# First layer: one tap of the 3x3 moved from PE to DVE in an image's first tile; scan: an unbroken rotation of the PSUM slots in a loop of three turns

## The edit

In the first tile of each image PE makes one tap of the 3x3 and DVE five; in the other tiles it stays at two and four. The waits that count DVE's steps follow from a table of steps per group. In the scan the slot of a group is its number modulo 3 throughout. So that this number is known when the program is built, the loop's body holds three turns (96 groups), three turns stand ahead of it, and it makes 15 passes.

```diff
@@ -366,8 +366,14 @@
         Q = NT * NCH
         GT = (NCH + 1) // 2
         G = NT * GT
-        TAPS_DVE = 9 - TAPS_PE - TAPS_ACT
-        STEPS = TAPS_DVE + 1
+        by_pe = [1] + [TAPS_PE] * (NT - 1)
+        steps = [9 - by_pe[g // GT] - TAPS_ACT + 1 for g in range(G)]
+        STEPS = sum(steps)
+
+        def taps_before(b, g):
+
+            return b * STEPS + (sum(steps[:g]) if g >= 0 else -sum(steps[g:])) + AHEAD
+
         BEHIND = 4
...
@@ -460,10 +466,10 @@
                             pe.wait_ge(grid_ready, after(b * Q + u - BEHIND + (c < NCH - 1)))
                             pe.wait_ge(h2_ready, room(b * G + t * GT + c // 2, 2))
                             for cc in range(c - c % 2, c + 1):
-                                for k in range(TAPS_PE):
+                                for k in range(by_pe[t]):
                                     r0 = 8 * cc + k // 3
                                     mm = pe.matmul(psD[:, cc % 4, :, 0:W], diag[:, t, k], grid[:, (t + s * NT) % 2, r0:r0 + 8, k % 3:k % 3 + W],
-                                                   start=k == 0, stop=k == TAPS_PE - 1)
+                                                   start=k == 0, stop=k == by_pe[t] - 1)
                                 mm.then_inc(dw_psum, 1)
...
@@ -525,7 +531,7 @@
             def norm2(b, s, unit):
                 t, lo, nc_, g = unit
                 n = HT[t][1]
-                act.wait_ge(dw_tap, (b * G + g + 1) * STEPS + AHEAD)
+                act.wait_ge(dw_tap, taps_before(b, g + 1))
...
-                        for n, k in enumerate(range(TAPS_PE, TAPS_PE + TAPS_DVE)):
+                        for n, k in enumerate(range(by_pe[t], 9 - TAPS_ACT)):
                             if n:
-                                v.wait_ge(dw_tap, after(q * STEPS + n - 1))
+                                v.wait_ge(dw_tap, taps_before(b, t * GT + lo // 2) + n)
                             r0 = 8 * lo + k // 3
                             v.scalar_tensor_tensor(a, grid[:, (t + s * NT) % 2, r0:r0 + 8 * nc_, k % 3:k % 3 + W], wdw[:, t, k:k + 1], a,
                                                    ALU.mult, ALU.add).then_inc(dw_tap, 1)
...
@@ -1307,25 +1313,25 @@
         y_rows = y_dram.rearrange("b j p l -> (b j) p l")
 
         G = S // 4
-        PG = 2 * G
+        PG = 6 * G
         FIRST, BY_POOL, SECOND, THIRD = range(4)
-        turn_of = [g % 3 for g in range(PG - 1)] + [2]
-
-        def slot(g, role):
-
-            return (turn_of[g % PG] + {FIRST: 0, BY_POOL: 2, SECOND: 1, THIRD: 0}[role]) % 3
-
-        def freed_by(g, at):
+        assert PG % 3 == 0
+
+        def slot(w, role):
+
+            return (w + {FIRST: 0, BY_POOL: 2, SECOND: 1, THIRD: 0}[role]) % 3
+
+        def freed_by(w, at):
 
             for back in range(0 if at == THIRD else 1, 4):
                 for role in (THIRD, SECOND, BY_POOL, FIRST):
-                    if (back > 0 or role < at) and slot(g - back, role) == (slot(g, SECOND) if at == -1 else slot(g, at)):
+                    if (back > 0 or role < at) and slot(w - back, role) == (slot(w, SECOND) if at == -1 else slot(w, at)):
                         return 4 * back - role
             raise AssertionError
 
-        def freed(k, d, g, at):
-
-            return after((2 * k + d) * S + 4 * g - freed_by(d * G + g, at))
+        def freed(k, d, g, w, at):
+
+            return after((2 * k + d) * S + 4 * g - freed_by(w, at))
 
         def multiplied(k, d, g, role):
...
@@ -1338,7 +1344,7 @@
         def by_groups(eng, group, lag):
 
 
-            def turn(k):
+            def turn(k, j):
                 for d in range(2):
                     for g in range(G):
                         def earlier(step, back, d=d, g=g):
@@ -1347,12 +1353,14 @@
                                 step(k, d, i)
                             elif d == 1:
                                 step(k, 0, S + i)
-                            elif not isinstance(k, int):
+                            elif not isinstance(k, int) or k > 0:
                                 step(k - 1, 1, S + i)
-                        group(k, d, g, earlier)
-            turn(0)
-            with eng.Fori(1, T) as k:
-                turn(k)
+                        group(k, d, g, (2 * j + d) * G + g, earlier)
+            for j in range(3):
+                turn(j, j)
+            with eng.Fori(1, B) as b:
+                for j in range(3):
+                    turn(3 * b + j, j)
             for step in lag:
                 step(T - 1, 1)
...
@@ -1430,20 +1438,20 @@
                     mm = pe.matmul(psY[:, lo:hi], ident[:], hc[:, i % CR, lo:hi], start=n == 0 and d == 0, stop=n == NS - 1)
                 mm.then_inc(hc_used, 1)
 
-            def group(k, d, g, earlier):
+            def group(k, d, g, w, earlier):
                 if g == 0:
                     pe.wait_ge(loaded[d], landed(k, LOADS))
-                pe.wait_ge(h_ready, freed(k, d, g, -1))
-                replicate_b(k, d, g, BY_POOL, slot(d * G + g, SECOND))
+                pe.wait_ge(h_ready, freed(k, d, g, w, -1))
+                replicate_b(k, d, g, BY_POOL, slot(w, SECOND))
                 earlier(add_up, 5)
-                pe.wait_ge(h_ready, freed(k, d, g, FIRST))
-                replicate_b(k, d, g, FIRST, slot(d * G + g, FIRST))
+                pe.wait_ge(h_ready, freed(k, d, g, w, FIRST))
+                replicate_b(k, d, g, FIRST, slot(w, FIRST))
                 pe.wait_ge(bsb_ready, after(copied(k, d, g)))
-                replicate_b(k, d, g, SECOND, slot(d * G + g, SECOND))
+                replicate_b(k, d, g, SECOND, slot(w, SECOND))
                 earlier(add_up, 4)
                 earlier(add_up, 3)
-                pe.wait_ge(h_ready, freed(k, d, g, THIRD))
-                replicate_b(k, d, g, THIRD, slot(d * G + g, THIRD))
+                pe.wait_ge(h_ready, freed(k, d, g, w, THIRD))
+                replicate_b(k, d, g, THIRD, slot(w, THIRD))
                 earlier(add_up, 2)
```

More of the change, by code:

```diff
@@ L516, in scaled_taps @@
                     if n == 0:
-                        act.wait_ge(dw_tap, (q - 1) * STEPS + AHEAD)
+                        act.wait_ge(dw_tap, taps_before(b, g - 1))
                     else:
@@ L567, in masked @@
                 if c == 0:
-                    pool.wait_ge(dw_tap, (b * G + t * GT - GT) * STEPS + AHEAD)
+                    pool.wait_ge(dw_tap, taps_before(b, t * GT - GT))
                 pool.wait_ge(up_ready, after(b * Q + u))
@@ L703, in image @@
                         v.wait_ge(tap_added, (q + 1) * (TAPS_ACT - 1) + AHEAD)
-                        v.wait_ge(dw_tap, after(q * STEPS + TAPS_DVE - 1))
+                        v.wait_ge(dw_tap, taps_before(b, t * GT + lo // 2) + 9 - by_pe[t] - TAPS_ACT)
                         v.tensor_tensor(a, tap_sum[:, (t * GT + lo // 2) % 2, 0:8 * nc_], a, ALU.add).then_inc(dw_tap, 1)
@@ L1460, in _, with copy_b, decay @@
                 act.sem_inc(stored[c], 16)
-            def copy_b(k, d, g):
+            def copy_b(k, d, g, w):
                 act.wait_ge(b_ready, after(4 * copied(k, d, g)))
                 act.wait_ge(h_ready, room((2 * k + d) * S + 4 * g + BY_POOL, 4))
-                act.activation(bsb[:], psB[:, slot(d * G + g, SECOND), 0:SC], ACT.Copy).then_inc(bsb_ready, 1)
-            def decay(k, d, g, role):
+                act.activation(bsb[:], psB[:, slot(w, SECOND), 0:SC], ACT.Copy).then_inc(bsb_ready, 1)
+            def decay(k, d, g, w, role):
                 i = 4 * g + role
@@ L1471, in decay @@
                 if role == BY_POOL:
-                    act.wait_ge(h_ready, freed(k, d, g, BY_POOL))
-                    out = psB[:, slot(d * G + g, BY_POOL), 0:SC]
+                    act.wait_ge(h_ready, freed(k, d, g, w, BY_POOL))
+                    out = psB[:, slot(w, BY_POOL), 0:SC]
                 else:
@@ L1495, in store, with group @@
                 act.dma_start(y_rows[k, :, t0:t0 + SC], y[:, t0:t0 + SC]).then_inc(stored[NSC - 1 - c], 16)
-            def group(k, d, g, earlier):
+            def group(k, d, g, w, earlier):
                 if g == 0:
                     act.wait_ge(loaded[d], landed(k, LOADS))
-                copy_b(k, d, g)
+                copy_b(k, d, g, w)
                 earlier(keep, 5)
-                decay(k, d, g, FIRST)
-                decay(k, d, g, BY_POOL)
-                decay(k, d, g, SECOND)
+                decay(k, d, g, w, FIRST)
+                decay(k, d, g, w, BY_POOL)
+                decay(k, d, g, w, SECOND)
                 earlier(store, 5)
-                decay(k, d, g, THIRD)
+                decay(k, d, g, w, THIRD)
             def rest(k, d):
@@ L1516, in _, with times_b @@
             dve.sem_inc(h_ready, AHEAD)
-            def times_b(k, d, g, role):
+            def times_b(k, d, g, w, role):
                 i = 4 * g + role
@@ L1521, in times_b, with scan @@
```

(15 more changed lines are left out.)

## The program it belongs to

```python
# layer 0, HID = 576 channels inside
h = relu(_bn(_conv1x1(x, w_pw1), bn1_g, bn1_b, bn1_m, bn1_v)) * mask_dilate
h = h * vector[:, :, None, None]
h = relu(_bn(_dwconv3x3(h, w_dw), bnd_g, bnd_b, bnd_m, bnd_v)) * mask
h = h * vector[:, :, None, None]
h = _bn(_conv1x1(h, w_pw2), bn2_g, bn2_b, bn2_m, bn2_v) * mask
return x + h
...
# layer 1, over L = 3136 positions, in 4 directions of 192 channels, N = 16 states each
def step(h, inp):
    x_t, dt_t, B_t, C_t = inp
    dA = jnp.exp(dt_t[..., None] * A)
    h = dA * h + (dt_t * x_t)[..., None] * B_t[:, :, None, :]
    return (h, jnp.einsum('bkdn,bkn->bkd', h, C_t))
```

## The kernel as it stood

| | |
|---|---|
| time, median of 3 | 27289.27 us (27255.41 to 27307.91) |
| the profiled execution | 27266.85 us, span 27265.0 us |
| busy in the span | PE 20807.1, DVE 22117.0, ACT 13770.4, POOL 16455.0 us |
| scan: the scans on DVE (L1542) | 6215.9 + 2090.1 + 2004.7 us, 1823, 1814 and 1766 ns each |
| scan: products by u on DVE (L1523) | 4263.0 us, 953 ns each |
| scan: DMA engines in its slices | busy for eight tenths or more, 190 to 200 GB/s in most slices |
| first layer: a tap on PE (L465), one chunk | 639 ns |
| first layer: a tap on DVE (L701), mean over group sizes | 1038 ns |

### Its profile

One profiled execution on the slowest core, in us unless ns is written; L12 is line 12 of the kernel. 1 busy time (PEld: TensorE's weight loads), 2 busy tenths in 40 slices (PEclk: granted clock), 3 DMA queues, 4 the chain that ended last, 5 costly groups with the idle time before them and its releaser, 6 DMA issues. The chain is left out here.

```text
span 27265.0 us, 288925 instructions
## 1 busy us (share of the span) xinstructions
PE 20807.1 (76%) x70907; PEld 10424.8 (38%) x70907; DVE 22117.0 (81%) x21752; ACT 13770.4 (51%) x17463; POOL 16455.0 (60%) x9444
## 2 busy tenths in 40 slices
PE   6888898776777777777777777777777368978888
PEld 2333343222333333333333333333333123575575
DVE  7777503888999999999999999999999763466676
ACT  4555514885444444444444444444444245545556
POOL 5666100006999999999999999999999420002003
PEclk9888999888999999999999999999999789987988
DMA  1000545778888888888888888888888893345435
GB/s 40 15 15 14 122 104 140 235 233 212 196 197 197 194 197 196 195 197 197 192 197 197 194 198 197 193 197 197 194 198 197 222 241 85 98 94 84 112 79 89
DMA packets 2000470, 4328.84 MB, mean 159 GB/s; under 512 B 654263, under 2 KB 927447, under 8 KB 1945722
## 3 DMA queue, kind: packets, MB, share of 16 engines
q1 hardware_dynamic: 1962586, 4162.02, 67.5%
q10 hardware_dynamic: 36096, 147.74, 1.7%
HBM read 3507.55 MB, written 801.75 MB: 158 GB/s over the span
## 5 line engine op out<-in xcount | busy, mean ns | idle before, releaser
L1573 POOL TENSOR_TENSOR scan_c_then_hc<-scan_h,scan_c_then_hc 128x784 f32<-128x784 f32 x6144 | 11221.3, 1849 | 701.9 <-DVE scan_h L1542 697.1
L1430 PE MATMUL scan_psY<-scan_c_then_hc,scan_ident 128*128 128x512 f32 (+1 forms) x24576 | 8988.2, 498 | 0.7 <-POOL scan_c_then_hc L1573 0.7
L1477 ACT ACTIVATE scan_da<-scan_dt,scan_at 128x784 f32<-128x784 f32 x4608 | 4345.4, 943 | 3959.2 <-DVE scan_h L1542 3959.2
L1542 DVE TENSOR_TENSOR_SCAN scan_h<-scan_da,scan_h,scan_psB 128x784 f32<-128x784 f32 x3456 | 6215.9, 1823 | 0.0
L1417 PE MATMUL scan_psB<-scan_brow,scan_sel 96*128 96x512 bf16 (+1 forms) x12288 | 2906.4, 339 | 3964.9 <-DVE scan_h L1542 3613.5
L1430 PEld LDWEIGHTS scan_psY<-scan_c_then_hc,scan_ident 128*128 128x128 f32 x24576 | 4394.7, 192 | 3695.8 <-issue 3050.6
L1565 POOL TENSOR_TENSOR scan_b_then_db<-scan_u,scan_b_then_db 128x784 f32<-128x784 f32 x1536 | 2847.6, 1854 | 4005.7 <-ACT scan_b_then_db L1465 4005.7
L1523 DVE TENSOR_TENSOR scan_psB<-scan_u,scan_psB 128x784 f32<-128x784 f32 x4608 | 4263.0, 953 | 477.6 <-PE scan_psB L1417 477.5
L1417 PEld LDWEIGHTS scan_psB<-scan_brow,scan_sel 96*128 96x128 bf16 x12288 | 850.9, 99 | 6004.7 <-DVE scan_h L1542 5366.3
L1465 ACT ACTIVATE scan_b_then_db<-scan_psB 128x784 f32<-128x784 f32 x1536 | 1266.1, 824 | 2747.1 <-PE scan_psB L1417 2747.1
L2428 POOL TENSOR_TENSOR output_tiny<-output_bq 128x1 f32<-128x1 f32 x224 | 95.0, 424 | 4209.2 <-DVE output_h L2480 4209.2
(11 more groups left out here) (251 smaller groups left out, 27037.5 us busy)
## 6 DMA issues: line engine op xcount, KB each, us to landing
scan_c_then_hc<-bc_rows SPq DMA_DIRECT2D x3072, 784.0 KB, 9.0
scan_dt<-dt SPq DMA_DIRECT2D x384, 392.0 KB
scan_u<-u SPq DMA_DIRECT2D x384, 392.0 KB
dt<-dt_dt SPq DMA_DIRECT2D x96, 896.0 KB, 4.2
u<-dt_u SPq DMA_DIRECT2D x96, 896.0 KB, 5.9
spectrum_y<-first_step SPq DMA_DIRECT2D x64, 1218.0 KB
y<-scan_y ACTq DMA_DIRECT2D x192, 392.0 KB, 8.3
scan_brow<-b_rows SPq DMA_DIRECT2D x384, 147.0 KB
```

Of the source, the lines that this page charges most:

```text
L1430: mm = pe.matmul(psY[:, lo:hi], ident[:], hc[:, i % CR, lo:hi], start=n == 0 and d == 0, stop=n == NS - 1)
L1477: act.activation(out, dt[d][:, t0:t0 + SC], ACT.Exp, bias=0.0, scale=at[d][:, n:n + 1]).then_inc(da_ready, 1)
L1542: dve.tensor_tensor_scan(h[:, n, way], decay[:, way], db[:, way], 0.0 if c == 0 else h[:, n, last:last + 1], ALU.mult, ALU.add).then_inc(h ...
L1573: pool.tensor_tensor(c, h[:, n], c, ALU.mult).then_inc(hc_ready, 1)
```

## Measured

New time over old: 0.9847, so faster.

The changed kernel takes 26864.28 us (median of 3 runs, 26837.5 to 26896.49) against 27289.27 us: the ratio is 0.9847, 95% interval 0.9824 to 0.987, or 425 us less. The forecast was 26908 us, in a range of 26840 to 26990 us.

A forecast was written before the change was run, and what follows sets the result against it. DVE was taken to set the scan's pace, and PE the pace at the start of first-layer images. From 27289 us, -366 us (scan) and -15 us (first layer) gave 26908 us, range 26840 to 26990 us.

The forecast's parts named there:

- The count of the waits: Scan: 94 DVE waits for rows of B are 48 slot breaks and 46 loop jumps; 14 jumps stay after the change.
- Both should reach the end, since DVE has no other slack: Scan: savings from removed breaks (-177 us) and 32 removed jumps (-189 us) both shorten the whole program.
- The strongest rival: Scan: DMA engines can't bring rows of C faster, scan keeps its length, DVE's added taps show: 27357 us.
- The size, -366 us for the scan: Scan: 48 breaks of 3.68 us go (-177 us) and 32 jumps of 5.91 us go (-189 us).
- The jump as a cost of PE: Scan loop's jump back: PE stands still 6.0 us for nothing the profile shows, and DVE loses 5.91 us.
- The milder miss: Scan: the pause belongs to a turn's end, not the jump; 189 us stay, time 27097 us; chance one in ten.
- The first layer, -15 us: First layer, first tile: one PE tap fewer per group leaves a gain of about 1 us per image over 16 images.

## Review

### Why the prediction was right, and where it missed

**The main cause: DVE, which set the pace of the scan, lost its waits at 48 slot breaks and 32 loop jumps.** The measured outcome is -425 us, and the scan stage alone is 397 us shorter (15112 to 14716 us). With only the scan changed the kernel took 26868 us, 421 us less than before, against 26864 us for the whole change. With the loop lengthened but the breaks kept the stage lost 184 us; taking out the breaks as well brought it to 404 us. The starts of DVE's groups in the trace give the prices, free of how the ends are recorded: an ordinary group takes 9.60 us; before, the step to the 32nd group took 13.50 us on average, a break of 3.9 us, and the step over a jump 15.52 us, a jump of 5.9 us. 48 x 3.9 + 46 x 5.9 = 459 us were lost before; after, 14 x 4.9 = 68 us.

**The count of the waits: right.** The prediction read 94 waits as 48 breaks and 46 jumps from their number and two timeline places, and said that 14 jumps would stay. Exactly 14 waits stayed beside the start of the stage.

**"Both should reach the end, since DVE has no other slack": right.** The ordinary group takes 9.60 us before and after (9.36 us where the scans carry no start), so nothing was given back.

**The strongest rival, that the DMA engines can't bring the rows of C faster: did not happen.** POOL's wait ahead of its products with C stayed put down to DVE's scans (697.1 us before, 715.1 us after), and the page shows about 201 GB/s in the scan's slices where it showed about 196.

**The size, -366 us for the scan: too small by 31 us.** Two terms were mis-sized. The break was taken at 3.68 us from one place, while its mean is 3.9 us: 48 x 0.2 = 10 us. And the prediction let the 14 remaining jumps cost what they had, 5.9 us each. They cost 4.9 us in the changed kernel (14 us in all) and 4.1 us with the scan changed alone. The last 6 us are records of groups 9.596 us apart instead of 9.600 (1536 groups). These two terms can't be held quite apart: in the changed kernel DVE's recorded starts slip ahead of the other engines' by 0.2 to 0.3 us within a pass and fall back at the jump, so a jump there costs nearer 4.6 us. By whole passes of three turns it is 0.55 us dearer than with the scan changed alone (920.44 against 919.89 us), and why stays open.

The break made the jump dearer: with the same three-turn body but the breaks kept, PE's pause was 6.07 us per jump, without them 4.3 us, and 4.7 us in the changed kernel (means of 14 jumps). The trace shows how long PE's own branch instruction takes. The view of the loop's line (min/median/max ns) of the kernel before, then after:

```profile
L1354 ACTq COMPARE_BRANCH  x47: 40/45/54, 6980.7 to 21475.7; - x47
L1354 PEldq COMPARE_BRANCH  x47: 83/7301/8097, 6980.9 to 21475.9; - x47
```

```profile
L1361 PEldq COMPARE_BRANCH  x15: 83/6021/6745, 8194.8 to 21080.7; - x15
```

The 83 ns are the branch that is not taken, at the end of the last pass. The taken one takes 7.3 us before and 6.0 us after. A taken branch is not dear everywhere. In another phase of the kernel before, a loop of 48 passes has PE's branch at 208 ns:

```profile
L226 PEldq COMPARE_BRANCH  x48: 76/208/208, 3531.8 to 4491.2; - x48
```

The records of the DMA packets tell what the branch of the scan waits for. Queue 8, of kind "instruction", brought 542 packets before and 462 where PE's loop alone was lengthened (2.5 fewer for each of PE's 32 lost jumps), while queue 14 stayed at 1246 and 1247. The first packet of queue 8 behind a taken branch starts 4.5 us after it before the change and 3.1 us after it, and the branch ends 1.34 and 1.39 us after that packet's end (medians of all taken branches of the scan). So the pause is the fetch of the loop's first instructions, and the cheaper jump is a fetch that starts earlier. That agrees with the Trainium skill, Runtime: NRT & Kernel Launch, section "Instruction fetch mechanics": "Branching breaks sequential prefetch", and a target outside the present window costs a fetch before execution goes on. The Trainium skill, Advanced Engine Details and Errata, section "Control Flow Timing", puts a compare-and-branch at about 108 ns; for PE's taken one in the scan the measurement differs and decides, 7.3 us.

Why a break one group ahead makes this fetch start later (4.6 us behind the branch with the same long body and the breaks, 3.0 us without them) can be read from the same records. The last pair of transfers with rows of C (784 KB each) ahead of the jump is issued shortly before it. With the breaks the second of the pair is issued 3.7 to 3.8 us ahead of the branch, without them 5.3 us (medians). Queue 1, which carries these rows, still starts 310 to 320 packets behind the branch in the first case and some 200 in the second. The fetch's first packet starts at every jump of the scan in all seven kernels whose traces were kept within the last 0.3 us of those packets, and none of queue 1 follows for 2 us. From that issue to the fetch it is 8.2 to 8.4 us in every kernel (medians; 7.7 to 8.9 us at single jumps), with and without breaks. So the fetch starts when the rows asked for ahead of it have come, and the break leaves about 1.5 us less between issue and branch in which they can come. This is read from the traces; no run moved that issue alone.

**The jump as a cost of PE: half the story.** The prediction named only PE's pause. With PE's loop alone lengthened to three turns, and the breaks kept, the stage lost 110 us; with the loops of all engines lengthened it lost 184 us. The difference comes from ACT, which stood at its own jump for 6.3 us while PE waited 3.1 us for it. The full change lengthens all loops, so the sum did not suffer from this.

**The milder miss, that the pause belongs to the end of a turn and not to the jump: did not happen.** 47 turns of the changed kernel are followed by another, 14 of them with a jump. At the other 33 ends the step between groups is 9.6 us, that of an ordinary group.

**The first layer, -15 us: this step failed.** The layer ends 6 us later than before (2 us later than in the latest of the kernels with the old layer). The prediction weighed PE's shorter share against DVE's longer taps and took all of DVE's other operations as fixed. PE's share went as forecast: the waits of 2.03 us ahead of the second and third group are gone, and the wait ahead of the first group is 1.3 us shorter. But the first two steps between groups took 13.4 and 11.5 us where 12.0 us were forecast, the first tile became 3.7 us longer, and two waits for PE, one in the second tile and one in the third, grew by 1.3 us each (means of 14 images). In all DVE's waits fell for PE from 386.5 to 345.7 us and for POOL from 111.7 to 32.1 us, 120 us together. Against that stand 66 us of added taps and 55 us of output operations that became slower (their means went from 862 and 1127 to 1153 and 1380 ns). They ran beside POOL's tap sums for 87 us in all before and for 162 us after. In the kernel before, an addition of the input (L687) with no tap sum beside it took 0.62 us on average, and one wholly beside a tap sum 2.38 us. The timeline of the kernel after shows it, DVE and then POOL:

```profile
1042.26 0.98 DVE L691 TENSOR_TENSOR l_out<-l_out,l_mask 96x448 f32<-96x448 f32 x1
1043.27 2.38 DVE L693 TENSOR_TENSOR l_out<-l_out,l_x 96x448 f32<-96x448 f32 x1
1045.58 2.49 DVE L691 TENSOR_TENSOR l_out<-l_out,l_mask 96x448 f32<-96x448 f32 x1
1048.11 0.62 DVE L693 TENSOR_TENSOR l_out<-l_out,l_x 96x448 f32<-96x448 f32 x1
```

```profile
1042.72 4.88 POOL L587 TENSOR_TENSOR l_tap_sum<-l_tap_sum,l_taps 128x896 f32<-128x896 f32 x2
```

An operation of 0.62 us takes 2.4 us while POOL adds. With POOL's sums in the first tile cut to one row the output operations fell from 266 to 196 us and the layer ended 54 us earlier, which shows the cause; the 15 that stayed over 2 us ran beside the sums that were left in full. It agrees with the Trainium skill, SBUF — State Buffer, section "Who interferes with whom", which has a VectorE instruction with two SBUF inputs contend with a GpSimd instruction that reads SBUF; the output operations have two, the taps, with one operand in PSUM, kept their 1038 ns (those of two chunks took 1156 ns beside a tap sum and 1154 ns without one).

**What lies outside.** The profiled spans differ by 430 us, the scan by 397 us, the first layer by 6 us the other way. The phases behind the scan, which no run changed, took 5785 us before and 5751 us after, and from 5764 to 5815 us in the five other kernels, in which only the scan or the first layer was varied. They move by tens of us from run to run, so 20 or 30 us of the total belong to no part of the change.

### What to carry to other kernels

Count the waits of the engine that sets the pace and match the count to the loop: a number equal to passes less one is the jump, a number equal to passes is something that every pass does once. A loop whose jump stalls the chain that sets the pace can be given a longer body, so that it jumps less often, but on all engines of the chain, since each pays for its own jump. Look also at what the DMA queues still have to bring when the jump comes: here the fetch of the loop's first instructions started only when the rows asked for ahead of it had landed. When work is moved between engines, ask which SBUF-only operations of DVE will then run beside GpSimd; such an operation can cost four times its usual time.

### What was not expected of the hardware

- A taken branch of PE at the end of a long loop body took 7.3 us (median), and 6.0 us in the changed kernel; ACT lost 6.3 us at its own, though its branch is recorded with 45 ns. In another loop PE's taken branch took 0.21 us. The cost of an engine's jump is then read from the idle time behind it, not from the branch.
- The pause at a jump went with the time since the last large transfers were issued: 6.07 us of PE with 3.7 us between issue and branch (a break one group ahead), 4.3 us with 5.3 us between them (no break), and the fetch 8.2 us behind the issue in both.
- Recorded durations can grow with no loss of time. In the profile after, the median of the scans is 1977 ns for 1826 ns, and the starts of the groups are still 9.60 us apart. With the same scan and the old first layer the median was 1825 ns. Within a pass the recorded ends drift away from the starts, and a wait of DVE at the jump sets them back (two products by u are recorded with 2.11 us just ahead of it and with 1.86 us behind it). Starts, not durations, are to be compared; they slipped by 0.2 to 0.3 us in a pass.
